# A graph network layer pair: node features loaded feature-major, and both layer norms' small operations merged

### What does this kernel compute?

```python
# layer 0: mean of edge features per node, then a two-layer perceptron
agg = segment_sum(edge_attr, dst) / maximum(counts, 1.0)[:, None]
h = relu(concatenate([x, agg], -1) @ W1 + b1)          # 256 -> 256
x = layernorm(x + h @ W2 + b2)                         # 256 -> 128
# layer 1: attention over the edges of each node, 8 heads
q, k, v = split(x @ qkv_w.T + qkv_b, 3, axis=1)
scores = (q[dst] * k[src]).reshape(-1, 8, 16).sum(-1) * 16 ** -0.5
w = segment_softmax(scores, dst)
x = layernorm(x + segment_sum(v[src] * w, dst) @ out_w.T + out_b)
# layernorm(x) = (x - mean) / sqrt(var + 1e-5)
```

### What was edited?

A copy of x that is laid out feature-major, group by group, is a further input (`xTt`). Each step loads its 256 KB tile straight into the place where x had to be transposed into, now in SBUF; TensorE transposes the mean alone. x in its own layout is still loaded for the residual sum, under a semaphore of its own. The two layer norms of the node stage keep their means and variances side by side in one tile, so that one square root, one reciprocal and one product a step serve both; the output's normalization takes them from the step before. The tile `xf` takes the place of `xT` and `aT`, and the padding of VectorE's instructions ahead of the loop goes from 40 to 80.

```diff
-PAGE_PAD = 40
+PAGE_PAD = 80
...
-        xT = sb("xT", [P, 2, GROUP])
-        aT = sb("aT", [P, 2, GROUP])
+        xf = sb("xf", [P, 4, GROUP])
+        xT, aT = xf[:, 0:2, :], xf[:, 2:4, :]
...
+        def both_norms(g):
+
+            return slice(0 if inside(g - 4, NG) else TILES, 2 * TILES if inside(g - 6, NG) else TILES)
...
             def x_load(g, k):
-                wait(sp, s["n_T"], g - 3)
+                wait(sp, s["n_lo"], g - 3)
+                stand(sp, "gate_sp")
+                sp.dma_start(xf[:, k, :], xTt[bass.ds(g, 1), :, :].rearrange("g f n -> (g f) n")).then_inc(xT_in[k], 16)
                 wait(sp, s["n_z"], g - 3)
                 stand(sp, "gate_sp")
-                sp.dma_start(xn[:, k, :, :], node_rows(x, g)).then_inc(node_in[k], 16)
+                sp.dma_start(xn[:, k, :, :], node_rows(x, g)).then_inc(x_in[k], 16)
...
             def node_act(g, k, _=None):
                 if inside(g, NG):
+                    act.wait_ge(xT_in[k], slot_count(g, k, 16))
+                    wait(act, s["n_h"], g - 1)
+                    nc.scalar.activation(x_hi[:, k % 2, :], xf[:, k, :], ACT.Copy).then_inc(s["n_x_hi"], 1)
+                if inside(g - 4, NG) or inside(g - 6, NG):
+                    if inside(g - 4, NG):
+                        act.wait_ge(s["n_aggr"], g - 3)
+                    if inside(g - 6, NG):
+                        act.wait_ge(s["n_aggr2"], g - 5)
+                    cols = both_norms(g)
+                    nc.scalar.activation(sd[:, k, cols], mv[:, k, cols, 1], ACT.Sqrt, bias=eps[:, :])\
+                        .then_inc(s["n_sd"], 1)
+                if inside(g, NG):
                     act.wait_ge(s["n_T"], g + 1)
-                    wait(act, s["n_h"], g - 1)
-                    nc.scalar.activation(x_hi[:, k % 2, :], banks[0][:, :], ACT.Copy).then_inc(s["n_x_hi"], 1)
-                    nc.scalar.activation(a_hi[:, k % 2, :], banks[1][:, :], ACT.Copy).then_inc(s["n_evac"], 1)
-                h, m = g - 4, k
-                if inside(h, NG):
-                    act.wait_ge(s["n_aggr"], h + 1)
-                    nc.scalar.activation(sd1[:, m, :], mv1[:, m, :, 1], ACT.Sqrt, bias=eps[:, :])\
-                        .then_inc(s["n_sd"], 1)
-                h, m = g - 6, (k - 6) % 4
-                if inside(h, NG):
-                    act.wait_ge(s["n_aggr2"], h + 1)
-                    nc.scalar.activation(sd2[:, m, :], mv2[:, m, :, 1], ACT.Sqrt, bias=eps[:, :])\
-                        .then_inc(s["n_sd2"], 1)
+                    nc.scalar.activation(a_hi[:, k % 2, :], banks[k % 2][:, :], ACT.Copy).then_inc(s["n_evac"], 1)
                 h, m = g - 7, (k - 7) % 4
                 if inside(h, NG):
-                    act.wait_ge(s["n_nb2"], h + 1)
+                    act.wait_ge(s["n_nb"], g - 4)
+                    last = (k - 1) % 4
...
                 if inside(z, NG):
                     dve.wait_ge(s["n_y"], z + 1)
+                    dve.wait_ge(x_in[kz], slot_count(z, kz, 16))
...
-                if inside(n, NG):
-                    dve.wait_ge(s["n_sd"], n + 1)
-                    V.reciprocal(rs1[:, k, :], sd1[:, k, :]).then_inc(s["n_rs"], 1)
                 if inside(g, NG):
                     dve.wait_ge(s["n_x_hi"], g + 1)
                     wait(dve, s["n_h"], g - 1)
-                    V.tensor_tensor(x_lo[:, k % 2, :], banks[0][:, :], x_hi[:, k % 2, :], ALU.subtract)
...
+                    V.tensor_tensor(x_lo[:, k % 2, :], xf[:, k, :], x_hi[:, k % 2, :], ALU.subtract)
+                if inside(n, NG) or inside(t, NG):
+                    cols = both_norms(g)
+                    dve.wait_ge(s["n_sd"], g - 3)
+                    V.reciprocal(rs[:, k, cols], sd[:, k, cols]).then_inc(s["n_rs"], 1)
                 if inside(g, NG):
                     dve.wait_ge(s["n_evac"], g + 1)
-                    V.tensor_tensor(a_lo[:, k % 2, :], banks[1][:, :], a_hi[:, k % 2, :], ALU.subtract)\
+                    V.tensor_tensor(a_lo[:, k % 2, :], banks[k % 2][:, :], a_hi[:, k % 2, :], ALU.subtract)\
                         .then_inc(s["n_lo"], 1)
+                if inside(n, NG) or inside(t, NG):
+                    dve.wait_ge(s["n_rs"], g - 3)
+                    V.scalar_tensor_tensor(nb[:, k, cols], mv[:, k, cols, 0], -1.0, rs[:, k, cols], ALU.mult, ALU.mult)\
+                        .then_inc(s["n_nb"], 1)
...
-                if inside(t, NG):
-                    dve.wait_ge(s["n_sd2"], t + 1)
-                    V.reciprocal(rs2[:, kt, :], sd2[:, kt, :]).then_inc(s["n_rs2"], 1)
                 if inside(r, NG):
                     dve.wait_ge(s["n_stats2"], r + 1)
                     stand(dve, "gate_dve")
                     for j in range(TILES):
-                        i = V.bn_aggr(mv2[:, kr, j, :], st2[:, kr % 2, j, :])
+                        i = V.bn_aggr(mv[:, kz, TILES + j, :], st2[:, kr % 2, j, :])
                     i.then_inc(s["n_aggr2"], 1)
-                if inside(t, NG):
-                    dve.wait_ge(s["n_rs2"], t + 1)
-                    V.scalar_tensor_tensor(nb2[:, kt, :], mv2[:, kt, :, 0], -1.0, rs2[:, kt, :], ALU.mult, ALU.mult)\
-                        .then_inc(s["n_nb2"], 1)
...
             def node_pe(g, k, _=None):
                 if inside(g, NG):
-                    pe.wait_ge(node_in[k], slot_count(g, k, 32))
-                    wait(pe, s["n_evac"], g)
-                    wait(pe, s["n_lo"], g)
-                    for src, bank in ((xn, 0), (an, 1)):
-                        for j in range(TILES):
-                            i = T.transpose(banks[bank][:, j * P:(j + 1) * P], src[:, k, j, :], ident[:, :])
+                    pe.wait_ge(node_in[k], slot_count(g, k, 16))
+                    wait(pe, s["n_lo"], g - 1)
+                    for j in range(TILES):
+                        i = T.transpose(banks[k % 2][:, j * P:(j + 1) * P], an[:, k, j, :], ident[:, :])
                     i.then_inc(s["n_T"], 1)
```

More of the change, by code:

```diff
@@ L49, with build @@
 NEEDS_FOUND = 21
-def build(nc, x, attrT, dst_tile, next_tile, src_tile, dst_row, prev_row, first_dst, last_dst, w1, b1, w2, b2, qkv_wT, qkv_b, out_wT,
+def build(nc, x, xTt, attrT, dst_tile, next_tile, src_tile, dst_row, prev_row, first_dst, last_dst, w1, b1, w2, b2, qkv_wT, qkv_b, out_wT,
           out_b, ident_c, head_sum_c, out):
@@ L121, in build @@
         st1 = sb("st1", [P, 2, TILES, 6])
[L122 to L125, removed]
         st2 = sb("st2", [P, 2, TILES, 6])
[L127 to L130, removed]
+        mv = sb("mv", [P, 4, 2 * TILES, 2])
+        sd = sb("sd", [P, 4, 2 * TILES])
+        rs = sb("rs", [P, 4, 2 * TILES])
+        nb = sb("nb", [P, 4, 2 * TILES])
         def lend(tensor, n, cols, dt=F32, parts=P):
@@ L178, in build @@
             a_same a_scan a_back a_mean
-            w1_split n_T n_x_hi n_evac n_lo n_h n_relu n_y n_z n_stats n_aggr n_sd n_rs n_nb n_x1 n_x1_act n_z2 n_stats2 n_aggr2 n_sd2 n_rs2 n_nb2 n_out needs_made
+            w1_split n_T n_x_hi n_evac n_lo n_h n_relu n_y n_z n_stats n_aggr n_sd n_rs n_nb n_x1 n_x1_act n_z2 n_stats2 n_aggr2 n_out needs_made
             e_xd e_T e_evac e_q e_k e_v e_qT e_vT e_qk e_s e_mx e_keep e_drop e_rise e_decay e_prob e_pv e_den e_acc
@@ L188, in build @@
         node_in = [sem(f"node_in{k}") for k in range(4)]
+        x_in = [sem(f"x_in{k}") for k in range(4)]
+        xT_in = [sem(f"xT_in{k}") for k in range(4)]
         x1_out = [sem(f"x1_out{k}") for k in range(4)]
@@ L530, in node_act @@
                 h, m = g - 7, (k - 7) % 4
                 if inside(h, NG):
-                    act.wait_ge(s["n_nb2"], h + 1)
+                    act.wait_ge(s["n_nb"], g - 4)
+                    last = (k - 1) % 4
                     for j in range(TILES):
                         i = nc.scalar.activation(o2[:, m, j, :], o2[:, m, j, :], ACT.Identity,
-                                                 bias=nb2[:, m, j:j + 1], scale=rs2[:, m, j:j + 1])
+                                                 bias=nb[:, last, TILES + j:TILES + j + 1],
+                                                 scale=rs[:, last, TILES + j:TILES + j + 1])
@@ L538, in node_act @@
                 if inside(h, NG):
-                    act.wait_ge(s["n_nb"], h + 1)
+                    act.wait_ge(s["n_nb"], g - 3)
                     for j in range(NORM1_DVE, TILES):
                         i = nc.scalar.activation(x1[:, m, j, :], x1[:, m, j, :], ACT.Identity,
-                                                 bias=nb1[:, m, j:j + 1], scale=rs1[:, m, j:j + 1])
+                                                 bias=nb[:, m, j:j + 1], scale=rs[:, m, j:j + 1])
                     i.then_inc(s["n_x1_act"], 1)
@@ L741, in node_dve @@
                     wait(dve, s["n_h"], g - 1)
-                    V.tensor_tensor(x_lo[:, k % 2, :], banks[0][:, :], x_hi[:, k % 2, :], ALU.subtract)
[L743 to L746, removed]
```

(17 more changed lines are left out.)

### What does the profiler show before the change?

The page is one execution under the profiler, slowest core; times in us unless marked ns, Lnnn a source line. Parts: engine busy times, 40 slices in busy tenths (PEclk is TensorE's granted clock), DMA queues, the critical chain, the costliest instruction groups (busy, mean ns, idle before and its releaser), DMA issues. The chain is left out here.

```text
span 1289.0 us, 25548 instructions
## 1 busy us (share of the span) xinstructions
PE 1058.7 (82%) x5742; PEld 775.2 (60%) x5742; DVE 1053.3 (82%) x3543; ACT 913.1 (71%) x2104; POOL 824.3 (64%) x797
## 2 busy tenths in 40 slices
PE   3667999999999999999995588888777776777662
PEld 2446878888888888888884245554444443444442
DVE  6764788989898989989898288999887888888872
ACT  3664789898898989898988446666565665666482
POOL 2777777767777751212122755777777777777775
PEclk9766999999999999999998789899998999899975
DMA  9999576667777775656564221112211222122111
GB/s 341 366 391 312 165 222 214 226 212 229 226 226 232 223 223 189 199 180 203 179 200 152 71 46 38 42 44 49 50 53 51 53 55 55 50 56 57 53 40 35
DMA packets 111883, 193.54 MB, mean 150 GB/s; under 512 B 35180, under 2 KB 44978, under 8 KB 107348
## 3 DMA queue, kind: packets, MB, share of 16 engines
q1 hardware_dynamic: 81816, 123.37, 30.7%
q0 software_dynamic: 25088, 43.70, 12.2%
q10 hardware_dynamic: 4924, 25.92, 5.1%
HBM read 97.72 MB, written 102.72 MB: 156 GB/s over the span
## 5 line engine op out<-in xcount | busy, mean ns | idle before, releaser
L390 POOL DMA_INDIRECT rows<-table_scratch,gather_i x196 | 197.2, 1006 | 233.9 <-SPq L358 174.6
L390 POOL DMA_INDIRECT attr_sb<-table_scratch,src_idx x196 | 211.6, 1080 | 78.1 <-issue 74.8
L383 POOL DMA_INDIRECT out<-an,out_idx x196 | 216.4, 1104 | 64.1 <-issue 61.1
L383 POOL DMA_INDIRECT table_scratch<-rows,scatter_i x196 | 195.5, 997 | 72.2 <-issue 51.0
L996 PE MATMUL bank<-w_sb,hT 128*128 128x128 f32 x1568 | 201.1, 282 | 0.0
L996 PEld LDWEIGHTS bank<-w_sb,hT 128*128 128x128 f32 x1568 | 182.4, 192 | 22.2 <-issue 22.2
L534 ACT ACTIVATE o<-o,nb,rs 128x128 f32<-128x128 f32 x392 | 160.8, 487 | 0.0
L585 ACT ACTIVATE xT<-bank 128x512 f32<-128x512 f32 x49 | 29.3, 597 | 167.8 <-PE bank L1018 167.8
L549 ACT ACTIVATE hT<-bank,b_sb 128x512 f32<-128x512 f32 x196 | 122.3, 676 | 6.3 <-PE bank L985 6.3
L541 ACT ACTIVATE x<-x,nb,rs 128x128 f32<-128x128 f32 x294 | 123.1, 487 | 2.6 <-DVE nb L745 2.6
L518 ACT ACTIVATE x_hi<-bank 128x512 fp32r<-128x512 f32 x98 | 58.6, 598 | 72.8 <-PE bank L971 67.7
(11 more groups left out here) (140 smaller groups left out, 2778.7 us busy)
## 6 DMA issues: line engine op xcount, KB each, us to landing
xn<-x SPq DMA_DIRECT2D x98, 256.0 KB
an<-table_scratch SPq DMA_DIRECT2D x98, 256.0 KB
table_scratch<-x SPq DMA_DIRECT2D x98, 256.0 KB
out<-o SPq DMA_DIRECT2D x98, 256.0 KB
table_scratch<-mx ACTq DMA_DIRECT2D x24, 1024.0 KB, 10.7
reset_sb<-reset_scratch SPq DMA_DIRECT2D x49, 128.0 KB
an<-attrT SPq DMA_DIRECT2D x6, 1024.0 KB, 9.4
attr_sb<-attrT SPq DMA_DIRECT2D x5, 1024.0 KB, 9.3
```

Of the source, the lines that this page charges most:

```text
L383: pool.indirect_dma_start(out=target, out_offset=bass.IndirectOffsetOnAxis(ap=index[:, j:j + 1], axis=0), in_=source(j), in_offset=None, b ...
L390: pool.indirect_dma_start(out=target(j), out_offset=None, in_=source, in_offset=bass.IndirectOffsetOnAxis(ap=index[:, j:j + 1], axis=0), b ...
```

### What were the times without the change?

| | |
|---|---|
| median of 3 runs | 1291.49 us |
| profiled execution, its own time | 1290.89 us |
| its span in the profile | 1289.0 us |
| TensorE busy | 1058.7 us (82%) |
| VectorE busy | 1053.3 us (82%) |
| ScalarE busy | 913.1 us (71%) |
| GpSimd busy | 824.3 us (64%) |
| DMA | 193.54 MB, mean 150 GB/s |

### What was expected?

TensorE's step was taken to bound the node stage, 5.91 us falling to 5.47 us. The gain was summed as 45 x 0.22 + 53 x 0.42 = 32 us, giving 1259 us, with 1247 to 1283 us holding 8 times in 10.

### What happened to the run time?

Faster: a run takes 3.1% less time than it did.

The changed kernel takes 1251.52 us (median of 4 runs, 1249.25 to 1255.86) against 1291.35 us for the kernel before beside it: a ratio of 0.969, 95% interval 0.967 to 0.972, or some 40 us less. The profiled execution has a span of 1247.4 us.

What follows compares the result with a forecast made beforehand.

Steps and rivals of the forecast that it cites:

- the limit: Node stage: TensorE sets the pace, its step going from 5.91 to 5.47 us, with ScalarE and VectorE near 5.1 to 5.2 us.
- ScalarE's room: Node stage: ScalarE loses one square root, 0.19 us, and ends near 5.1 to 5.2 us of work against TensorE's 5.47 us.
- the cost of the fifth stream: First 45 node steps: DMA time rises from 4.4 to 5.3 us in a 5.47 us step, so 0.22 us gain each.
- The full effect: Node stage: four transposes fewer on TensorE save 0.44 us in each of 98 steps, 43 us.
- 0.42 us for the last 53 steps: Node stage after the first 45 steps: each of 53 steps gains 0.42 us, 22 us in all.
- The strongest way to the other side: First 45 node steps: late neighbour means stretch steps to 6.5 us, costing 27 against 22 us; about 1296 us; slower overall 0.07.

### Why was the prediction right, and where it mis-sized a term?

**The main cause.** The kernel became faster because TensorE, which issues its work in the node stage without a gap, makes four transposes less in each of 98 steps: a step went from 5.91 to 5.50 us. With every other part of the change in place, but four transposes more a step, so that TensorE's time alone was put back, the kernel took 1289.7 us in place of 1251.5 us and its step was 5.91 us again. With the feature-major load alone and the norms left apart it took 1251.9 us. The kernel before took 1291.4 us beside the changed one and 1293.9 us beside these two.

**What the prediction said of the limit was right.** It read from the timeline that TensorE's parts follow each other with no wait for another engine, while ScalarE waited 0.62 us and VectorE 0.52 us in each step, and that the two would stay under the new step. After the change they are busy for 114.0 and 111.3 us of 120 us, TensorE is the limit still, and ScalarE waits 0.20 us for it. ScalarE's room was smaller than forecast: it was to have 5.1 to 5.2 us of work a step, and at 280 to 600 us it waits for only 0.25 us a step on the average, which leaves 5.25 us of 5.50.

The Trainium skill, in "Perfetto Trace Analysis", section "Identifying the Most-Contended Engine", says that the busy share of matmuls is no good measure of how close TensorE is to its peak, and to use the share of the peak arithmetic rate that is reached and the busy share of the weight loads instead. In this trace the weight loads are busy for 100.2 of 120 us before and 97.7 us after, 84% and 81%, in stretches in which TensorE waits for no other engine; what showed the limit was the distance from one part's start to the next one's.

**That the merged norms would bring nothing by themselves follows from it, and it held.** They take a square root of 0.19 us, a reciprocal and a product off engines that were waiting. With the norms merged and x still transposed the kernel took 1295.2 us beside 1293.9 us, ratio 1.0005 (0.998 to 1.003); ScalarE's wait for TensorE grew by 0.18 us. That they are not needed as room for the shorter step was open until it was run: without them VectorE and ScalarE are busy for 115.4 and 116.2 of 120 us, and the step is 5.51 us all the same. VectorE then waits for only 3.6 us in all from 280 to 600 us, so a still shorter step of TensorE would soon meet it.

**The step that failed is a term of the sum: the cost of the fifth stream.** The prediction added 0.84 us of DMA time for the new load of 256 KB to the 4.4 us a step that it had read as a share of 0.75, got 5.3 us in a step of 5.47 us, a share of 0.97, and for that reason counted only half of the gain, 0.22 us, for the first 45 steps. The share rose to 0.90, which is 4.9 us a step, and the stream's own time was sized about right: with the residual's load of x cut from 256 to 8 KB a step the share fell to 0.76, by 0.77 us a step. What was wrong is the cost taken from it. It was zero in the steady steps: those at 280 to 400 us are 5.49 us long and those at 500 to 600 us 5.51 us, and with the load cut 120 us held 723 matmuls as against 721. So the first 45 steps gave 0.41 us each in place of 0.22 us, some 8.5 us more than was counted, which is more than the distance of 7.5 us from the 1259 us forecast to the 1251.5 us measured.

The trace shows how the load of x keeps ahead of its reader. The 74th load went out at 504.10 us, as the 73rd conversion began (504.08 us), and the conversion that reads it began at 509.58 us, 5.5 us later. When loads of x land is not in the trace; the two stores of 256 KB landed 3.6 and 3.9 us after their issue. That this lead is why no steady step waited is argued from these times, and no kernel with a shorter lead was run.

**Two smaller terms went the other ways.** The full effect was put at 0.44 us a step, and the sum used 0.42 us for the last 53 steps without giving a reason for the difference; the step became shorter by 0.41 us. That the 0.42 us came so close is luck, as the cause of the loss was not foreseen: the part from the first W1 matmul to the bias went from 2.93 to 2.97 us, 0.04 x 98 = 4 us given back. On the other side TensorE no longer waits for a load of x, which it did for 2.4 us once early in the stage. The kernel with four transposes more, which is without this wait too, spent 568.5 us from the first to the last bias matmul, and the kernel before 571.4 us: of these 2.9 us the wait is 2.4 us. In the changed kernel ScalarE waited once, for 3.5 us, for a load of the feature-major x, and TensorE stayed busy meanwhile.

**The strongest way to the other side**, late loads of the mean that stretch the early steps to 6.5 us, did not come about. TensorE waited for the mean twice as the stage began, 5.7 us in all, where the kernel before had waited for it once, 3.1 us; at 300 to 400 us it waited for no load at all.

### What carries over to other kernels?

When an engine issues without a gap and the others wait for it, the distance from the start of the part that is removed to the start of the next one, times the number of steps, is an estimate of the gain, until the engine next in line is full; here that was 0.44 us read and 0.41 us found, times 98. A high DMA share was no cost by itself in this kernel, where the loads go out about a step ahead. So compare the time from a load's issue to its reader with the time that it takes to land, before a part of the gain is taken away for a share that looks full. The operations taken off engines that waited became waiting.

### What did the runs show of the hardware?

At a DMA share of 0.90, with 282 GB/s over five streams of 256 KB a step and gathers beside them, TensorE waited for no load at 300 to 400 us, and GpSimd waited 12 times for 0.3 us for its own gathers. The share goes further, as the row of the kernel after at 80 to 100 us shows, where the table is filled with zeros and the edge features are loaded: 414 GB/s.

```profile
80.00:100.00 20.00, 13.18 (x61) 9.14 (x60) 12.48 (x10) 11.29 (x42) 15.42 (x16) 0.63 1.02 414
```

The Trainium skill, in "DMA: Bandwidth & Descriptors", section "Specifications", states about 358 GB/s per core for HBM, which is half of a stack's 716 GB/s, and 435 GB/s for the ports of SBUF. The 414 GB/s lie between the two, with one core at work; the 282 GB/s of the steady steps lie below both.

ScalarE's conversion of a 128x512 tile took 598 ns from PSUM and 622 ns from SBUF, 24 ns more. The Trainium skill, in "Perfetto Trace Analysis", section "Optimizing Scalar/DVE Operations", gives ScalarE about 93 ns of access overhead on SBUF and 51 ns on PSUM; the trace agrees in the direction, and its difference is smaller.

The twelve W1 matmuls, up to the bias, took 2.93 us in the kernel before and with eight transposes of the mean (502.79 to 505.72 us), and 2.97 us in the changed kernel and with the load alone (504.35 to 507.32 us), all at a granted clock of 1.0. What makes the 0.04 us was not isolated.
